# A decoder layer on one core: the last group of sequences by halves, its rows in x's tile, tables loaded ahead

**Profile.** The page is one execution under the profiler, slowest core; times in us unless marked ns, Lnnn a source line. Parts: engine busy times, 40 slices in busy tenths (PEclk is TensorE's granted clock), DMA queues, the critical chain, the costliest instruction groups (busy, mean ns, idle before and its releaser), DMA issues. The chain is left out here.

```text
span 544.4 us, 25975 instructions
## 1 busy us (share of the span) xinstructions
PE 483.6 (89%) x11232; PEld 399.9 (73%) x11232; DVE 380.4 (70%) x1069; ACT 355.6 (65%) x826; POOL 96.9 (18%) x102
## 2 busy tenths in 40 slices
PE   1899999999989899999988999999989999775416
PEld 1587788778878788788876888888878888564315
DVE  5778977766795988766786987857786987514531
ACT  4778776766767667687767677686769576432111
POOL 1221211111122121320122211421110213201120
PEclk9999999999989999999999999999999999886756
DMA  8900000001010100120110100221000100200021
GB/s 324 279 4 4 4 4 4 4 3 42 4 43 2 42 4 4 42 81 9 36 42 4 41 4 4 61 62 41 4 4 4 41 4 24 59 20 20 0 77 39
DMA packets 15264, 20.35 MB, mean 37 GB/s; under 512 B 1200, under 2 KB 12976, under 8 KB 15152
## 3 DMA queue, kind: packets, MB, share of 16 engines
q1 hardware_dynamic: 13872, 14.49, 8.0%
q0 software_dynamic: 1280, 4.20, 2.8%
HBM read 16.60 MB, written 2.10 MB: 34 GB/s over the span
## 5 line engine op out<-in xcount | busy, mean ns | idle before, releaser
L450 ACT COPY states<-states 128x512 f32<-128x512 f32 (+1 forms) x160 | 94.6, 591 | 91.0 <-DVE states L661 84.5
L661 DVE TENSOR_TENSOR states<-states,spans 128x512 f32<-128x512 f32 x128 | 88.5, 691 | 15.0 <-ACT states L450 4.2
L364 POOL TENSOR_TENSOR rnorm<-norm_sq,neg_half 128x4 f32<-128x4 f32 x32 | 33.0, 1032 | 289.4 <-DVE norm_sq L704 289.4
L1147 PE MATMUL acc<-wo_sb,oT_sb 128*128 128x256 f32 x256 | 62.0, 386 | 0.7 <-ACT oT_sb L477 0.7
L1062 PE MATMUL ring<-wv_sb,xnT 128*128 128x256 f32 x384 | 54.5, 290 | 1.0 <-DVE wv_sb L895 1.0
L1049 PE MATMUL ring<-xnT,wk_sb 128*128 128x512 f32 x192 | 53.6, 415 | 1.7 <-DVE xnT L767 1.6
L1049 PE MATMUL ring<-xnT,wq_sb 128*128 128x512 f32 x192 | 53.4, 413 | 0.1
L1147 PEld LDWEIGHTS acc<-wo_sb,oT_sb 128*128 128x128 f32 x256 | 47.4, 195 | 6.2 <-ACT oT_sb L477 0.9
L692 DVE COPY_PREDICATED blocks<-owned,lo_bank 128x128 f32<-128x128 uint32 x128 | 38.5, 301 | 18.4 <-PE lo_bank L1072 15.0
L1049 PE MATMUL ring<-xnT,wg_sb 128*128 128x512 f32 x192 | 50.2, 396 | 0.3 <-DVE wg_sb L895 0.3
L1062 PEld LDWEIGHTS ring<-wv_sb,xnT 128*128 128x128 f32 x384 | 48.0, 188 | 1.5 <-DVE wv_sb L895 1.1
(11 more groups left out here) (147 smaller groups left out, 879.8 us busy)
## 6 DMA issues: line engine op xcount, KB each, us to landing
x_buf<-x_dram SPq DMA_DIRECT2D x4, 512.0 KB, 4.1
ctxT_sb<-ctxT_dram SPq DMA_DIRECT2D x8, 256.0 KB, 3.6
ctx_sb<-ctx_dram SPq DMA_DIRECT2D x4, 512.0 KB, 4.6
out_dram<-x_mid SPq DMA_DIRECT2D x8, 256.0 KB, 2.2
states<-wk_dram SPq DMA_DIRECT2D x1, 1024.0 KB, 5.9
states<-wg_dram SPq DMA_DIRECT2D x1, 1024.0 KB, 8.0
states<-wq_dram SPq DMA_DIRECT2D x1, 1024.0 KB, 10.0
v_sb<-wv_dram SPq DMA_DIRECT2D x1, 1024.0 KB, 12.1
```

The costliest lines, as they stand in the source:

```text
L364: nc.gpsimd.tensor_tensor(rnorm[:, m % 4, GB:2 * GB], norm_sq[:, GB:2 * GB], neg_half[:, GB:2 * GB], ALU.pow).then_inc(rk_set, 1)
L450: nc.scalar.copy(dst, src).then_inc(carry_set, 1)
L661: nc.vector.tensor_tensor(dst, src, by, ALU.mult).then_inc(decayed, 1)
L1147: last = mm(accs[z][:, D * m:D * m + D], oT_sb[:, n % 2, T * b:T * b + T], wo_sb[:, h], start=(h == 0 and m == 0), stop=(h == H - 1 and m ...
```

**Old kernel.**

| what | value |
|---|---|
| median of three runs | 547.12 us (544.78 to 547.32) |
| profiled execution, its own time | 546.16 us |
| span of its trace | 544.4 us |
| TensorE matmul busy | 483.6 us, 89% of the span |
| VectorE, ScalarE, GpSimd busy | 380.4, 355.6, 96.9 us |
| TensorE matmul, busy tenths in the last six of 40 slices | 7, 7, 5, 4, 1, 6 |
| granted TensorE clock, mean of the span | 0.956 |

**Computes.**

```python
x = x + attn(layernorm(x))                 # gated linear attention, 8 heads of 128, then Wo
# cross attention, per sequence
proj   = ctx @ W.T
alpha  = softmax(layernorm(x) @ proj.T)
x = x + alpha @ ctx
# experts, per sequence: two of eight are chosen from the mean row
y      = layernorm(x)
gate   = softmax(y.mean(axis=1) @ gate_w.T)
top_w, top_i = top_k(gate, 2);  top_w = top_w / (top_w.sum(-1) + 1e-8)
h      = gelu(y @ down_w[top_i].T + down_b[top_i]) * top_w
x = x + sum_k(h_k @ up_w[top_i_k].T + top_w_k * up_b[top_i_k])
```

**Modification.** The sums of the last group are kept in x's own tile and stored from there. The third group's up product is placed behind the last Wo product on TensorE, its GELU behind the copies of the last head's blocks on ScalarE, and its last sum behind the two normalizations on VectorE. Single-element activations on ScalarE load the tables of Exp and Gelu ahead of their use. In the last group, the second half's rows and scores come before the first half's probabilities; gate, choice, gathers (with a semaphore for each half), down and up weights, hidden units and sums go by halves, and each half's biases and up products accumulate in its own bank.

```diff
         def fill_order():
...
-                order.extend(tail_slot(n, "B"))
+                if n < U:
+                    order.extend(tail_slot(n, "B"))
             order.append(("oT", U - 1))
-            t = NG - 1
-            order.extend([("gate", t, 0), ("downT", t, 0), ("downT", t, 1), ("hid", t, 0), ("up", t, 0), ("up", t, 1)])
+            order.extend(tail_slot(U, "B"))
+            order.extend((kind, NG - 1, z) for kind in ("gate", "downT") for z in range(2))
...
+        last_rows = x_buf[:, (NG - 1) % 2]
...
# SyncE
-                sp.dma_start(out[b:b + 2].rearrange("b t d -> t b d"), x_mid[:, 2 * z:2 * z + 2]).then_inc(out_free, 16)
+                rows = x_mid if t < NG - 1 else last_rows
+                sp.dma_start(out[b:b + 2].rearrange("b t d -> t b d"), rows[:, 2 * z:2 * z + 2]).then_inc(out_free, 16)
...
# GpSimd
-            def fetch_experts(t, sequences):
-                pool.wait_ge(idx_set, t + 1)
+            def fetch_experts(t, sequences, k=0):
+                pool.wait_ge(idx_set, t + 1 + k)
...
-                        bass.IndirectOffsetOnAxis(ap=row_idx[:, b:b + 1], axis=0)).then_inc(sel_in, 16)
+                        bass.IndirectOffsetOnAxis(ap=row_idx[:, b:b + 1], axis=0)).then_inc(sel_in[b // 2], 16)
...
-            fetch_experts(NG - 1, range(GB))
+            for z in range(2):
+                fetch_experts(NG - 1, (2 * z, 2 * z + 1), z)
...
# ScalarE
             expand_wide(U - 1)
-            tail_part(U, "early")
             expand_blocks(U - 1)
             oT_out(U - 2)
+            tail_part(U, "early")
             oT_out(U - 1)
+
+            nc.scalar.activation(warm[:], neg_half[:, 0:1], ACT.Exp)
...
+            def half_gelu(z):
+                act.wait_ge(half_mm[z], MM_HID)
+                for m in range(2):
+                    b = 2 * z + m
+                    last = nc.scalar.activation(hidden[:, b], half_bank[z][1][:, T * m:T * m + T], ACT.Gelu,
+                                                bias=sel[:, b, 2 * D:2 * D + 1])
+                last.then_inc(half_out[z], 1)
+
+            t = NG - 1
             half_rows(0, TO_X2T)
-            act.wait_ge(out_set, 2 * (NG - 1))
+            half_rows(1, TO_X2T)
+            act.wait_ge(tail_mm, TAIL["up", t - 1, 1])
             half_probs(0)
-            half_rows(1, TO_X2T)
             half_probsT(0)
             half_probs(1)
             half_probsT(1)
             half_rows(0, TO_X3T)
             half_rows(1, TO_X3T)
-            gate_exp_out(NG - 1)
-            downT_out(NG - 1)
-            gelu(NG - 1)
+            for z in range(2):
+                gate_exp_out(t, slice(2 * z, 2 * z + 2), z)
+            nc.scalar.activation(warm[:], neg_half[:, 0:1], ACT.Gelu)
+            downT_out(t, 0)
+            half_gelu(0)
+            downT_out(t, 1)
+            half_gelu(1)
...
# VectorE: gate_products, gate_logits, choose, choice_weights and weigh_up take a slice of sequences, as here
-            def weigh_up(t):
-                dve.wait_ge(sel_in, 16 * GB * (t + 1))
-                dve.wait_ge(weight_e_set, t + 1)
-                up = sel[:, :, D:2 * D]
...
+            def weigh_up(t, of=slice(0, GB), k=0):
+                for z in range(2):
+                    if of.start <= 2 * z < of.stop:
+                        dve.wait_ge(sel_in[z], 16 * 2 * (t + 1))
+                dve.wait_ge(weight_e_set, t + 1 + k)
+                up = sel[:, of, D:2 * D]
...
             o_scaled(U - 1)
-            tail_part(U, "end")
...
                 if step == AT_MID:
-                    dve.wait_ge(out_free, 16 * 2 * (NG - 1))
-                    done(nc.vector.tensor_tensor(x_mid[:, two], half_bank[z][0][:].rearrange("p (b d) -> p b d", b=2),
-                                                 x_buf[:, (NG - 1) % 2, two], ALU.add), z)
+                    done(nc.vector.tensor_tensor(last_rows[:, two], half_bank[z][0][:].rearrange("p (b d) -> p b d", b=2),
+                                                 last_rows[:, two], ALU.add), z)
...
+            def half_last(z):
+                dve.wait_ge(half_mm[z], MM_UP)
+                two = slice(2 * z, 2 * z + 2)
+                nc.vector.tensor_tensor(last_rows[:, two], half_bank[z][0][:].rearrange("p (b d) -> p b d", b=2),
+                                        last_rows[:, two], ALU.add).then_inc(out_set, 1)
+
+            t = NG - 1
+            pair = (slice(0, 2), slice(2, 4))
+            half_sum(0, AT_MID)
+            half_variance(0, AT_MID)
+            half_sum(1, AT_MID)
             half_xn(0, 1)
-            half_mid(1, AT_MID)
+            half_variance(1, AT_MID)
             half_xn(1, 1)
+            tail_part(U, "end")
             half_max(0)
+            half_max(1)
             half_rsum(0)
-            half_max(1)
-            half_mid(0, AT_MID2)
+            half_sum(0, AT_SUM2)
+            half_variance(0, AT_SUM2)
             half_rsum(1)
+            half_sum(1, AT_SUM2)
             half_xn(0, 2)
-            half_mid(1, AT_MID2)
+            half_variance(1, AT_SUM2)
             half_xn(1, 2)
             half_pooled(0)
+            dve.wait_ge(half_row[0], AT_POOLED)
+            gate_products(t, pair[0])
             half_pooled(1)
-            t = NG - 1
-            dve.wait_ge(half_row[0], AT_POOLED)
+            gate_logits(t, pair[0], 0)
             dve.wait_ge(half_row[1], AT_POOLED)
...
-            gate_logits(t)
-            choose(t)
-            choice_weights(t)
-            weigh_up(t)
-            last_residual(t)
+            gate_products(t, pair[1])
+            choose(t, pair[0], 0)
+            gate_logits(t, pair[1], 1)
+            choice_weights(t, pair[0])
+            choose(t, pair[1], 1)
+            choice_weights(t, pair[1])
+            weigh_up(t, pair[0], 0)
+            weigh_up(t, pair[1], 1)
+            half_last(0)
+            half_last(1)
...
# TensorE
-                tail_part(n, "B")
                 if n < U:
+                    tail_part(n, "B")
                     levels(n, RUNS[2])
...
             output_projection(U - 1)
+            tail_part(U, "B")
...
             half_transposed(1, MM_X2T)
+            half_scores(1)
             half_probsT(0)
-            half_scores(1)
             half_context(0)
...
             for z in range(2):
+                gate(t, slice(2 * z, 2 * z + 2), z).then_inc(tail_mm, 1)
+
+            def half_bias(z):
+
+                pe.wait_ge(weight_e_set, t + 1 + z)
+                pe.wait_ge(half_row[z], AT_SUM2)
+                for m in range(2):
+                    b = 2 * z + m
+                    mm(half_bank[z][0][:, D * m:D * m + D], weight_e[:, b:b + 1].broadcast_to([P, P]), upb_sb[:],
+                       start=(m == 0), stop=False)
+
+            def half_hidden(z):
+                pe.wait_ge(downT_set, 2 * t + 1 + z)
                 pe.wait_ge(half_out[z], TO_X3T)
-            gate(t).then_inc(tail_mm, 1)
-            for z in range(2):
-                down_transposed(t, z).then_inc(tail_mm, 1)
-            hidden_units(t).then_inc(tail_mm, 1)
-            for z in range(2):
-                up_projection(t, z).then_inc(tail_mm, 1)
...
+            def half_up(z):
+                pe.wait_ge(half_out[z], TO_GELU)
+                pe.wait_ge(up_set, t + 1 + z)
...
+            half_bias(0)
+            half_bias(1)
+            down_transposed(t, 0).then_inc(tail_mm, 1)
+            half_hidden(0)
+            down_transposed(t, 1).then_inc(tail_mm, 1)
+            half_up(0)
+            half_hidden(1)
+            half_up(1)
```

More of the change, by code:

```diff
@@ L145, in decoder_kernel @@
         wk_in, wg_in, wq_in, wv_in = (sem(n) for n in ("wk_in", "wg_in", "wq_in", "wv_in"))
-        w_in, c_in, ctx_in, ctxT_in, out_free, sel_in = (
-            sem(n) for n in ("w_in", "c_in", "ctx_in", "ctxT_in", "out_free", "sel_in"))
+        w_in, c_in, ctx_in, ctxT_in, out_free = (
+            sem(n) for n in ("w_in", "c_in", "ctx_in", "ctxT_in", "out_free"))
+        sel_in = (sem("sel_in0"), sem("sel_in1"))
         x_in = (sem("x_in0"), sem("x_in1"))
@@ L238, in freed_by @@
                     "probsT": (probsT_set, n + 1), "cross": (cross_set, pair), "x3T": (x3T_set, pair),
-                    "gate": (logits_in, n + 1), "keys": (keys_set, pair), "downT": (downT_set, pair),
+                    "gate": (logits_in, n + 1 + name[2]), "keys": (keys_set, pair), "downT": (downT_set, pair),
                     "hid": (gelu_set, n + 1), "up": (out_set, pair)}[kind]
@@ L251, in decoder_kernel @@
         NORM_AT = {name: j for j, name in enumerate(NORMS)}
-        (MM_WO, MM_X2T, MM_SCORES, MM_PT, MM_AV, MM_X3T) = range(1, 7)
-        (TO_X2T, TO_PROBS, TO_PT, TO_X3T) = range(1, 5)
+        (MM_WO, MM_X2T, MM_SCORES, MM_PT, MM_AV, MM_X3T, MM_HID, MM_UP) = range(1, 9)
+        (TO_X2T, TO_PROBS, TO_PT, TO_X3T, TO_GELU) = range(1, 6)
         (AT_MID, AT_STATS, AT_MEAN, AT_VAR, AT_XN, AT_MAX, AT_NEG_MAX, AT_RSUM,
```

(159 more changed lines are left out.)

**After the run.** New time over old: 0.9641, so faster.

The changed kernel takes 526.29 us (median of four runs, 525.52 to 528.21), the kernel before 546.35 us beside it. The medians lie 20.1 us apart. The ratio is 0.9641, with a 95% interval of 0.9603 to 0.9679, which is 19.6 us of 546.35.

The account below looks back on a forecast made before the run. The prediction took latency to bound the kernel, one chain through all engines from the last head on. Its terms, 6.4 + 1.3 + 0.2 + 6.6 = 14.5 us, took 547.1 to 532.6 us; it predicted 532.8 us, range 529.5 to 537.5.

Parts of the forecast that it names:

- The experts: From the last gather's landing to the last sum: first half's work done around that landing, 13.2 us becoming 6.6, saving 6.6.
- the head of the chain: Last head to first transposes: GELU, up product and store wait leave the chain; transposes 6.4 us earlier.
- the cross attention: Middle of the chain, last group: Exp table load of 1.28 us goes into idle time, reordered halves; net 1.3 us.
- gate and gathers: Between cross attention and experts: VectorE's small operations done twice, last gather about as late relative to the stage; 0.2 us.
- the forecast of about 7 us for that sum: In the head: first sum over the last Wo product could come about 7 us earlier, without waiting for x_mid's store.

**Why the prediction came out short.**

The main cause of the measured outcome is the one forecast: from the last head on, one chain runs through all engines, and links were taken off it. From the end of the copies of the third group's transposed down weights, a point that both traces share, to the end the kernel before took 68.8 us and the changed one 49.4, which is 19.4 us. The experts gave 7.1 of them, the head of the chain 7.0, the cross attention 4.35, gate and gathers 1.0. The forecast was 14.5 us, and the step that failed is the size of the cross attention: no term stood for TensorE's clock, and none for a gain by the new order.

The head, forecast 6.4 us: the first transposes came 6.95 us earlier. Putting the third group's up product back between the last two Wo products made them 3.47 us later, the largest single piece, forecast at 3.5. That this product would stand before the transposes was right too: the normalized rows were ready at 489.08, and TensorE began at 489.64, behind it. The other two moves were not undone alone; by the traces, the third group's GELU behind the copies of the last head's blocks gave 1.5 us, as forecast (TensorE's wait ahead of the last head's product fell from 2.31 to 0.77 us). That the first sum over the last Wo product no longer waits for a store gave 0.7, where the forecast of about 7 us for that sum left 2.0 (it began 1.88 us behind the start of the last Wo product, now 1.17). Another 1.7 us had no term: in the profiled execution of before, TensorE had a clock of 0.63 from 480 to 484.6 us, behind those 2.31 us without work. The kernel before with only filler products behind the last Wo product runs the same code up to there; its profiled execution kept full clock behind the same wait and reached the transposes 1.68 us sooner. Against that execution the head gained 5.3. So that the head came out near its forecast is in part luck. How often before loses this is not shown: its profiled execution (546.16 us) lay at its median, the one with fillers (542.90 us) was the second fastest of ten.

The cross attention, forecast 1.3 us as the Exp table load of 1.28 net of the new order: it gained 4.35. I summed links with the durations of before, and those were in part durations at half clock. What the runs showed in its place is that three moves (the up product behind the last Wo product, the Exp table ahead, the second half's rows and scores ahead of the first half's probabilities) also close TensorE's idle gaps, so that it stays at full speed up to the second context product. Each move undone alone reopens one gap: with the up product back between the Wo products, 2.87 us idle and 2.42 us lost in the stage; without the Exp load ahead, 1.38 us idle and 2.85 us lost, of which the load is 1.26; with the old order, 1.94 us idle and 1.24 us lost where the clock stayed full, 2.85 us where it fell. The last two are traces of one program, so 1.61 us between them come with the clock alone. The losses of the three moves add to more than 4.35, so they are not separate gains: one open gap can be enough, though not in every execution. The opposite test agrees: in the kernel before, filled with products in the first gap only, the stage gained 0.38 us and the time nothing measurable (ratio 0.9994, 0.9955 to 1.0033), because a late first maximum and the table load behind it left the next gap, of 2.06 us. By an estimate, 1.26 for the load and 1.24 for the order leave 1.85 us of the 4.35 for the clock; in the three runs with one move undone and a falling clock, 1.6 to 2.4 us of the loss are left behind the load or the order.

The order itself, which I had as a cost to the first half and a help to the second with no net gain, was mis-sized too: undone, with the clock that then often falls, it made the ratio to the kernel before 0.9735 and 0.9747, in two sets of runs, against 0.9641.

Gate and gathers, forecast 0.2 us: 1.0. The first gather starts 2.2 us sooner after the second normalization, but the wait from there to the last landing is 1.2 us longer, because the second half's indices come only after VectorE has worked the small operations of the first half. The last gather, put at about as late as before, starts 0.9 us sooner.

The experts, forecast 6.6 us: 7.1, from 13.15 us behind the last landing to 6.04. That they also run at full clock at the end (1.00, where it was 0.58 before) suggested that the early bias products had made the gain. With the biases put back beside the up products the median was 526.35 us against 526.29, and the end 1.27 us later in its trace, so they are at most a small part of it. The overlap of the halves is what remains, argued and not shown: a run with the experts joint again was not made, and what the full clock gave there was not measured by itself.

The Trainium skill, on the page "TensorE: Matmul & The Clock Gate" under "What's actually happening", says that the throttled clock is TensorE's default state and that activity releases it. The traces agree: behind 3.58 us without work the first transposes and scores stood at 0.50 before, and at 1.00 in the changed kernel, where the up product ran right up to them.

**What to carry to other kernels.**

In a latency-bound tail, look at the granted clock before summing durations from it: work behind an idle gap may stand in the trace at twice its length (here transposes at 1.09 us for 0.60), and a change that closes all gaps can give more than its links (4.35 us here, of links worth 2.5), while one that closes only the first may give next to nothing (0.38 us). Work without a deadline (here another group's up product) is well put where the matrix engine would wait: putting it back cost 5.8 us in its trace. A table load that stood in the chain cost 1.26 us here, so load the table by a one-element activation at the end of the work before, where ScalarE idles and no chain waits.

**What the hardware showed that was not expected.**

An idle gap of 1.38 us was followed by half clock (2.08 us for a context product that takes 1.13), while in the changed kernel TensorE kept full clock through several gaps of 0.4 to 0.7 us. The length of a gap did not decide it alone: in one trace of the old order TensorE kept full clock behind 1.95 us without work, in the other it fell behind 1.94. So the same program can fall on either side: with the old order, executions took 527.5 and 527.6 us at a mean clock of 0.978 and 0.977, or 530.5 to 532.1 us at 0.968 to 0.971.

A table load cost what its record says: 1.28 us, with the activation 0.02 us behind it, and 1.26 us when it was put back into the chain. The Trainium skill, on the page "ScalarE: Activation LUTs" under "What ACT_TABLE_LOAD costs", adds a drain of about 1.38 us, 2.66 us for a switch. These traces do not show that drain, neither on a ScalarE that had been waiting nor where the load of the Gelu table came right behind a copy (at 480.91 us in the changed kernel, 0.01 us behind the copy's end, its activation at 482.21).
